# A four-layer graph network on one core: fewer record scatters in the relational attention, other operands for VectorE, weights and copies placed elsewhere

## The edit

- `SHARE` is 2 in place of 4, so 104 scatters leave the relational attention. They go to dense stages: the weight transposes and foldings of layers 1 and 3, the norm and the product of layer 2.
- In `attention` the weight that multiplies the rows is read from PSUM, where ScalarE writes it with an activation of its own, ahead of the one that writes it into the rows. The sums are cleared by a DMA and not by VectorE. In the attention of layer 3 (R == 1) the one-hot matrices are made by 16 operations with a scalar operand for each group, in place of two with broadcast operands.
- In `gather_sum` with `fresh` the placing matrices are made in the same way. In the sort the scan writes to PSUM, and the second order is numbered in two halves.
- The alpha weights by source are looked up in the sort. The records are read back in four pieces at the beginning of the first sum of layer 2, not in its norm.
- `project` in the SAGE layers loads the nodes' own rows in two parts (blocks 0 to 13, then the rest), and ScalarE waits for each part alone.
- The weights of layer 3 are prepared ahead of the first sum of layer 2.

```diff
-SHARE = 4
-ASIDE = {"e0": 26, "s0p": 90, "s1p": 90, "n1": 30, "l1p": 300, "l1d": 38}
+PIECES = 4
+OWN_PARTS = ((0, 2), (2, NI))
+SHARE = 2
+ASIDE = {"e0": 26, "s0p": 90, "s1p": 90, "l1x": 8, "l1f": 10, "n1": 32, "l1p": 300, "l1d": 38, "n2": 30, "l2p": 44, "l3f": 6, "l3w": 4}
...
# sort_edges
+        run = box.ps("run", [P, 512])
...
+                def weigh_types(out):
+                    nc.vector.tensor_scalar(out, t11[:, :], 0.0, alpha[:, 0:1], ALU.is_equal, ALU.mult)
+                    for r in range(1, R11):
+                        nc.vector.tensor_scalar(match[:, :], t11[:, :], float(r), alpha[:, r:r + 1], ALU.is_equal, ALU.mult)
+                        dve.drain()
+                        nc.vector.tensor_tensor(out, out, match[:, :], ALU.add)
+                        dve.drain()
...
-                            nc.vector.tensor_tensor_scan(run[:, a:b], onesw[:, a:b], match[:, a:b], begin, ALU.mult, ALU.add)
+                            nc.vector.tensor_tensor_scan(run[:, 0:b - a], onesw[:, a:b], match[:, a:b], begin, ALU.mult, ALU.add)
                             dve.drain()
-                            nc.vector.copy_predicated(pos[:, a:b], match[:, a:b].bitcast(I32), run[:, a:b])
+                            nc.vector.copy_predicated(pos[:, a:b], match[:, a:b].bitcast(I32), run[:, 0:b - a])
...
-                number(0, CE)
+                number(0, CE // 2)
+                number(CE // 2, CE)
...
+def unpack(nc, records, out, at):
+
+    n = T // PIECES
+    if at == 0:
+        nc.vector.memset(out.local[:, T:T + G], -1.0)
+        nc.vector.memset(out.weight[:, T:T + G], 0.0)
+        nc.vector.memset(out.other[:, T:], 0)
+    nc.vector.tensor_copy(out.other[:, at:at + n], records[:, :, 0])
+    nc.vector.tensor_copy(out.local[:, at:at + n], records[:, :, 1])
+    nc.vector.tensor_copy(out.weight[:, at:at + n], records[:, :, 3].bitcast(F32))
...
# gather_sum, SyncE, then VectorE
+                for q in range(PIECES if unpacked else 0):
+                    if q:
+                        sp.wait_ge(piece_out, q)
+                    sp.dma_start(records[:, :, :], c.rec_src_d[0:P * T, :].rearrange("(p t) f -> p t f", p=P)
+                                 [:, q * (T // PIECES):(q + 1) * (T // PIECES), :]).then_inc(piece_in, 16)
...
-                    nc.vector.tensor_tensor(
-                        place[h][:, :, :], c.iota[:, :].rearrange("p (o n) -> p o n", o=1).broadcast_to([P, G, P]),
-                        rank[:, h, :].rearrange("p (u o) -> p u o", o=1).broadcast_to([P, G, P]),
-                        ALU.is_equal).then_inc(places_made, 1)
+                    for u in range(G):
+                        last = nc.vector.tensor_scalar(place[h][:, u, :], c.iota[:, :], rank[:, h, u:u + 1], None, ALU.is_equal)
+                    last.then_inc(places_made, 1)
...
+                for q in range(PIECES if unpacked else 0):
+                    dve.wait_ge(piece_in, q * 16 + 16)
+                    unpack(nc, records, unpacked, q * (T // PIECES))
+                    dve.drain().then_inc(piece_out, 1)
...
# project, SyncE, then ScalarE
+                for h, (i, e) in enumerate(OWN_PARTS if own else ()):
+                    sp.dma_start(own[1][:, i * U:e * U, :],
+                                 own[0][i * U * P:e * U * P, :].rearrange("(b p) d -> p b d", p=P)).then_inc(own_in[h], 16)
...
+                for h, (first, end) in enumerate(OWN_PARTS):
+                    if own:
+                        act.wait_ge(own_in[h], 16)
+                    with nc.scalar.Fori(first, end) as i:
...
# attention
+        ps_weight = ps_top[:, 3 * P:3 * P + TH].rearrange("p (u h) -> p u h", h=H)
...
+                sp.dma_start(sums[:, :, :], c.zeros[:, :].rearrange("p (o c) -> p o c", o=1)
+                             .broadcast_to([P, NB + 1, ACCW])).then_inc(cleared, 16)
...
                     act.wait_ge(lowered, k + 2)
+                    nc.scalar.activation(ps_weight, below[:, :, :], ACT.Exp).then_inc(weighed, 1)
                     nc.scalar.activation(rows[:, slot * GA:slot * GA + GA, :].rearrange("p u (h c) -> p u h c", h=H)[:, :, :, D1],
                                          below[:, :, :], ACT.Exp).then_inc(weighed, 1)
...
                 def make_hot(k, h):
-                    for u0 in range(0, GA, G):
+                    for u in range(GA if R == 1 else 0):
+                        last = nc.vector.tensor_scalar(hot[h][:, u, :], c.iota[:, :], order.local[:, bass.ds(k * GA + u, 1)], None,
+                                                       ALU.is_equal)
+                    for u0 in range(0, GA if R > 1 else 0, G):
...
-                    dve.wait_ge(weighed, k + 1)
+                    dve.wait_ge(weighed, k * 2 + 2)
                     for q in range(NQ):
                         u0 = slot * GA + q * Q
                         m = rows[:, u0:u0 + Q, :].rearrange("p u (h c) -> p u h c", h=H)
-                        nc.vector.tensor_tensor(m[:, :, :, 0:D1], m[:, :, :, 0:D1], m[:, :, :, D1:C].broadcast_to([P, Q, H, D1]),
+                        w = ps_weight[:, q * Q:q * Q + Q, :].rearrange("p u (h o) -> p u h o", o=1)
+                        nc.vector.tensor_tensor(m[:, :, :, 0:D1], m[:, :, :, 0:D1], w.broadcast_to([P, Q, H, D1]),
                                                 ALU.mult).then_inc(messages, 1)
...
-                nc.vector.memset(sums[:, :, :], 0.0)
...
# layer2
+    normalize(nc, "n2", c, x, acc)
...
+        prepare3()
+        gather_sum(nc, "l2d", c, by_dst, by_dst.rel_other, support_d, acc, D, weighted=True, shift=3, unpacked=by_src)
```

More of the change, by code:

```diff
@@ L105, in _, with sort_edges @@
             nc.vector.tensor_scalar(c.node[:, :], c.diff[:, 0:1], -1.0, None, ALU.mult)
-def sort_edges(nc, c, ends, t8_d, t11_d, rec_d, pads_d, todo_d, by_dst, by_src,
+def sort_edges(nc, c, ends, t8_d, t11_d, alpha_d, rec_d, pads_d, todo_d, by_dst, by_src,
                x, x_d, h0_d, fresh):
@@ L129, in sort_edges @@
         match = box.sb("match", [P, CE])
-        run = box.sb("run", [P, CE])
         pos = box.sb("pos", [P, CE])
@@ L153, in sort_edges @@
         ps_tot = box.ps("ps_tot", [P, 512])[:, 0:NB]
-        ps_low = box.ps("ps_low", [P, 512])[:, 0:NB]
-        ps_nT = box.ps("ps_nT", [P, 512])[0:NB, 0:1]
+        counts = box.ps("counts", [P, 512])
+        ps_low, ps_nT = counts[:, 0:NB], counts[0:NB, 2 * NB:2 * NB + 1]
+        run = box.ps("run", [P, 512])
         ps_ends = box.ps("ps_end", [P, 512])
@@ L174, in sort_edges @@
         guess = box.sb("guess", [P, NB], I32)
+        alpha = box.sb("alpha", [P, R11])
+        alpha_in = box.sem("alpha_in")
         with nc.Block() as block:
@@ L186, in _ @@
                     sp.dma_start(d.rearrange("(p t) f -> p t f", p=P), pads[:, :, :]).then_inc(padded, 16)
+                sp.dma_start(alpha[:, :], alpha_d.rearrange("r o -> o r").broadcast_to([P, R11])).then_inc(alpha_in, 16)
                 for src, dst in node_rows(x_d, x):
@@ L291, in place @@
                     nc.vector.tensor_copy(records[:, :, 2], t8[:, :])
-                    nc.vector.tensor_copy(records[:, :, 3], t11[:, :])
+                    if k == 0:
+                        nc.vector.tensor_copy(records[:, :, 3], t11[:, :])
+                    else:
+                        weigh_types(records[:, :, 3].bitcast(F32))
                     dve.wait_ge(summed, k + 1)
@@ L319, in number @@
                             dve.drain()
-                            nc.vector.tensor_tensor_scan(run[:, a:b], onesw[:, a:b], match[:, a:b], begin, ALU.mult, ALU.add)
+                            nc.vector.tensor_tensor_scan(run[:, 0:b - a], onesw[:, a:b], match[:, a:b], begin, ALU.mult, ALU.add)
                             dve.drain()
-                            nc.vector.copy_predicated(pos[:, a:b], match[:, a:b].bitcast(I32), run[:, a:b])
+                            nc.vector.copy_predicated(pos[:, a:b], match[:, a:b].bitcast(I32), run[:, 0:b - a])
                             if b < CE:
-                                nc.vector.tensor_copy(begin, run[:, b - 1:b])
+                                nc.vector.tensor_copy(begin, run[:, b - a - 1:b - a])
                             dve.drain()
@@ L388, in _ @@
                 tile_buckets(0, by_dst)
+                dve.wait_ge(alpha_in, 16)
                 place(1, todo[:, 0:CE, :])
-                number(0, CE)
+                number(0, CE // 2)
+                number(CE // 2, CE)
                 row(todo[:, 0:EC, 4], P, 0, EC)
@@ L483, with gather_sum @@
     pass
-def gather_sum(nc, tag, c, order, index, table, acc, width, weighted=False, count=False, clear=True, load=(), fresh=None, shift=0):
+def gather_sum(nc, tag, c, order, index, table, acc, width, weighted=False, count=False, clear=True, load=(), fresh=None, shift=0,
+               unpacked=None):
     cols = width + (1 if count else 0)
@@ L513, in gather_sum @@
         got = box.sem("got")
+        if unpacked:
```

(88 more changed lines are left out.)

## What the kernel has to compute

```python
edge_index = jnp.stack([src, dst])
h = jnp.maximum(_layernorm(x), 0.0)
x = x + L0(h, edge_index)      # two SAGE convolutions: mean of the neighbours, two 256x256 products each
h = jnp.maximum(_layernorm(x), 0.0)
x = x + L1(h, edge_type_8)     # 8 relations, 8 heads of 32: softmax over the edges of a dst node
h = jnp.maximum(_layernorm(x), 0.0)
x = x + L2(h, edge_type_11)    # w = alpha[rel]; support = h @ weight
                               # segment_sum(w * support[src], dst) + segment_sum(w * support[dst], src) + bias
h = jnp.maximum(_layernorm(x), 0.0)
x = x + L3(h)                  # graph attention with 2 heads of 64, then a 128x256 product
```

## Where the time went without the edit

| what | value |
|---|---|
| time, median of 3 runs | 9540.3 us (9536.31 to 9543.46) |
| profiled execution, its own time | 9536.19 us |
| its span in the trace | 9534.4 us |
| GpSimd (POOL) busy | 6589.0 us, 69% of the span |
| TensorE (PE) matmul busy | 4706.1 us, 49% |
| VectorE (DVE) busy | 3963.1 us, 42% |
| ScalarE (ACT) busy | 1818.2 us, 19% |

### Profiler output for the unedited kernel

How to read it: one execution, slowest core, us unless ns; L and a number is a source line. 1 busy time by engine, 2 the same in 40 slices (tenths; PEclk the granted TensorE clock), 3 DMA queues, 4 the chain that set the end, 5 groups by cost and what they waited for, 6 DMA issues and landing times. The chain is left out here.

```text
span 9534.4 us, 121953 instructions
## 1 busy us (share of the span) xinstructions
PE 4706.1 (49%) x20884; PEld 3548.1 (37%) x20885; DVE 3963.1 (42%) x12018; ACT 1818.2 (19%) x5072; POOL 6589.0 (69%) x6566
## 2 busy tenths in 40 slices
PE   0000046654655566785555553555555555255554
PEld 0000034443544445343444332444444444244443
DVE  7782045454311113335666665222222221555554
ACT  0000000000100001214555553000000000255552
POOL 2787777777577774677777772677767777277771
PEclk9999987777777777897777776777777777655555
DMA  1001044445333333233333342333343334233333
GB/s 49 2 3 35 2 133 149 151 150 133 113 104 105 104 104 82 101 134 103 101 100 102 99 99 62 103 105 105 105 93 105 105 105 99 70 78 79 77 80 69
DMA packets 432724, 880.93 MB, mean 92 GB/s; under 512 B 147558, under 2 KB 251492, under 8 KB 425444
## 3 DMA queue, kind: packets, MB, share of 16 engines
q0 software_dynamic: 276352, 607.67, 25.0%
q1 hardware_dynamic: 156004, 269.31, 8.3%
HBM read 767.69 MB, written 108.83 MB: 92 GB/s over the span
## 5 line engine op out<-in xcount | busy, mean ns | idle before, releaser
L540 POOL DMA_INDIRECT g_rows<-h,g_idx x1664 | 1638.5, 985 | 560.4 <-issue 506.2
L598 PE MATMUL g_part<-g_rows,g_hot 128*128 128x257 f32 (+1 forms) x3328 | 1225.1, 548 | 902.7 <-DMA g_rows<-h,g_idx 898.9
L598 PEld LDWEIGHTS g_part<-g_rows,g_hot 128*128 128x128 f32 x3328 | 933.8, 288 | 1162.0 <-issue 953.2
L1033 POOL DMA_INDIRECT k_x<-l_rows,l1a_idx x832 | 934.0, 1123 | 268.0 <-issue 251.0
L1033 POOL DMA_INDIRECT k_x<-l_rows,l3a_idx x832 | 837.8, 1007 | 371.5 <-issue 235.9
L211 POOL DMA_INDIRECT rec_dst<-so_rec_ring,so_addr_ring x781 | 825.1, 1056 | 385.8 <-issue 240.0
L540 POOL DMA_INDIRECT l2d_rows<-support,l2d_idx x832 | 788.5, 948 | 386.1 <-issue 252.5
L540 POOL DMA_INDIRECT l2r_rows<-support,l2r_idx x832 | 788.7, 948 | 279.5 <-issue 252.5
L1168 PE MATMUL l1a_part<-k_x,l1a_hot 128*128 128x264 f32 x1664 | 658.0, 520 | 548.9 <-DVEq L1361 352.9
L598 PE MATMUL l2r_part<-l2r_rows,l2r_hot 128*128 128x256 f32 x1664 | 605.8, 543 | 456.3 <-DMA l2r_rows<-support,l2r_idx 456.3
L598 PE MATMUL l2d_part<-l2d_rows,l2d_hot 128*128 128x256 f32 x1664 | 599.8, 539 | 462.4 <-DMA l2d_rows<-support,l2d_idx 462.4
(11 more groups left out here) (416 smaller groups left out, 7965.8 us busy)
## 6 DMA issues: line engine op xcount, KB each, us to landing
g_keyrow<-edge_keys SPq DMA_DIRECT2D x104, 512.0 KB, 3.9
l_rows<-l1p_out SPq DMA_DIRECT2D x49, 1056.0 KB
g_rows<-h,g_idx POOLq DMA_INDIRECT x1664, 2.8
l1a_local_row<-edge_locals SPq DMA_DIRECT2D x52, 512.0 KB
l3a_local_row<-edge_locals SPq DMA_DIRECT2D x52, 512.0 KB
k_x<-l_rows,l1a_idx POOLq DMA_INDIRECT x832
l2d_rows<-support,l2d_idx POOLq DMA_INDIRECT x832, 2.7
l2r_rows<-support,l2r_idx POOLq DMA_INDIRECT x832, 2.7
```

Of the source, the lines that this page charges most:

```text
L540: pool.indirect_dma_start(out=rows[:, j, u, 0:width], out_offset=None, in_=table, in_offset=bass.IndirectOffsetOnAxis(ap=idx[:, j, u:u + 1 ...
L598: nc.tensor.matmul(flat(part[:, bass.ds(buckets[u] % RUNS, 1), 0:cols]), hot[:, j, u, :], rows[:, j, u, 0:cols], start=False, stop=True, s ...
L1033: pool.indirect_dma_start(out=rows[:, slot * GA + u, :], out_offset=None, in_=table, in_offset=bass.IndirectOffsetOnAxis(ap=idx[:, j, u:u ...
```

## Timing with the edit

Run time went down by 2.4%.

The changed kernel takes 9304.6 us (median of 4 runs, 9303.9 to 9305.2) against 9538.3 us of the kernel before beside it: a ratio of 0.9756, 95% interval 0.9739 to 0.9773, so 2.4% faster. The profiled execution took 9305.23 us, its span is 9303.5 us.

A forecast was written before the change was run, and what follows sets the result against it. The prediction took GpSimd's issue of indirect DMAs to bound the sort, gathers and both attentions. Gains of 140 + 30 + 40 + 20 + 40, less 10, made 260 us and 9280 us, range 9170 to 9400.

The forecast's parts named there:

- The sum: Whole kernel: 140 + 30 + 40 + 20 + 40 - 10 = 260 us faster, giving 9280 us.
- The scatters that leave the relational attention: Relational attention: two scatters fewer save 2.6 us a group, and quicker gathers add part of a 175 ns excess.
- The size of that cap: Relational attention: VectorE's 175 us wait for rows, 3.4 a group, caps the gain; second Exp takes back 0.4; 140 us taken.
- Sort: Sort: some 70 us lost to VectorE's big scans and copies; shorter pieces and PSUM should return 30 us.
- First gather: First gather: its half of the 985 ns mean is some 60 us above 948 ns; 40 us taken.
- SAGE: SAGE products: ScalarE waits 81 us before the first block; two-part loading gains 30 us there, 10 in the second layer.
- Attention of layer 3: Attention of layer 3: issue gets 20 us faster; VectorE's 2.8 us more work a group fits its wait of 4.4.
- the clearing of the sums: Both attentions: clearing by DMA was taken as nothing.
- Dense stages: Dense stages: moved scatters hide behind dense work, except about 10 us in the short weight stages.
- The way to the other side: Attentions, dense stages: VectorE's chain stretches over 4 us a group, 104 scatters show 130 us; about 9600 us, slower 0.03.

## Review

### Why the sum was right and some of its terms were not

**Main cause.** The kernel got 2.4% faster because GpSimd's queue of indirect DMAs, which bounded the sort, the first gather and the relational attention, got faster or shorter; 188 of the 231 us lie in these three stages. In the sort and the first gather (94 us) the number of issues is the same and each became quicker, because VectorE's long operations beside them were cut in two or took a form with one tensor input. In the relational attention (95 us) a gather fell from 1123 to 992 ns and two scatters a group left, and either of the two alone gives the whole gain.

**The sum.** 260 us were forecast and 234 measured (9538.3 to 9304.6 us). The terms missed by -45 us (relational attention), -13 (SAGE) and +22 (sort), so the total is closer than its parts partly by luck, and the 20 us of the attention of layer 3 are luck altogether.

**The scatters that leave the relational attention.** The forecast let two scatters fewer save 2.6 us in each group of 16 tiles, with the quicker gather beside them, under a cap by VectorE. The cap was the right idea, and it makes the two parts (fewer scatters, weights read from PSUM) interchangeable. With the 104 scatters put back alone the stage took 1426 us, with the old weighing put back alone 1412, with both 1517 (1423 with all of the change, 1518 before). Either part alone takes GpSimd off the path; the second finds nothing left. The move of the scatters, taken out of the full change, is worth 3 us there and costs 10 in the dense stages that took them in.

**The size of that cap: 140 us forecast, 95 measured.** Two numbers of it were off. The forecast counted VectorE's whole wait for gathered rows, 175 us, as 3.4 us a group; 20 of them (10.07 and 10.10) fell before the first two groups, where the row buffers are still being filled and where VectorE's clearing of the sums held up one gather for 10.6 us, and 3.1 a group were left. And it took the second Exp as 0.4 us a group, its length; VectorE's wait for ScalarE grew from 10.7 to 59.4 us, 0.9 a group. With gathered rows no longer late, ScalarE came last: with only one Exp again VectorE still waited 48 us for it. The time between groups fell from 27.9 to 26.2 us (means of groups 3 to 49), where 140 us over 52 groups would have made it 25.2.

**Sort: 30 us forecast, 52 measured.** The mechanism was right, and the lost issues had been counted (54 scatters in 100 us where 80 fit); the share of the 70 us that would come back was guessed too low. All of that window came back, to 80. It was the halves: with the scan's result in SBUF, numbering 782 columns at once in place of 391 (a scan of 1847 ns for 1032, a predicated copy of 1028 for 612) took the sort from 1181 to 1234 us. Which of the shortened operations counts, no run parts. The PSUM operand is worth 6.

**First gather: 40 us forecast, 42 measured.** Right in size and cause. With the old form of the placing operations put back the stage took 1123.5 us, before 1125.9.

**SAGE: 40 us forecast, 27 measured.** The step that failed is that ScalarE's 81 us of waiting for the nodes' own rows in the first product could fall by 30. It fell to 67 us; the gain of 13 is of the size of ScalarE's work on the 14 of 49 blocks that it can now do before the second load has landed. With one load again the wait is 80 us and the two products are back at their old lengths.

**Attention of layer 3: 20 us forecast, 20 measured, but not for the reason given.** The forecast had GpSimd's queue pace this stage, so that quicker issues would shorten it. GpSimd's queue did fill 20.6 of the 20.8 us of a group before, and it needed 41 us less after (837.8 + 235.9 before, 800.9 + 231.6 after, 19.9 a group), but the time between groups stayed at 20.8 us, and the gain lies at the two ends: 6 us until the second group and 13 in the last two groups. ScalarE's copies set the pace between, now just behind GpSimd's queue: without the copies of zeros the groups came every 20.15 us, and the stage took 1099 us (1127 with them). The runs do not part ScalarE's own queue from its round trip with TensorE. The weight in PSUM with its own Exp costs 7 us here: with the old weighing the stage took 1120. VectorE's added work was about 1 us a group (its busy time without the clearing rose from 562 to 612 us in 52 groups), not the 2.8 forecast.

The 6 us at the start go with the clearing of the sums, which the forecast took as nothing. No run puts the old clearing back, but the traces show it. Before, VectorE cleared them with a memset of 11 us, and the gather that GpSimd issued under it took 10.7 us:

```profile
8261.85 11.06 DVE L1373 MEMSET k_acc<- 128x13200 f32 x1 [2.69 <-issue]
8263.52 10.74 POOL L1033 DMA_INDIRECT k_x<-l_rows,l3a_idx  x1 [0.30 <-issue]
```

With the DMA that gather took 0.94 us, and the second group's rows were weighed 71 to 73 us after the stage's start in the changed kernel and in each run with the old weighing or the old one-hot form, before 78.4. The 13 us at the end stay in all these runs too; their cause is open.

**Dense stages.** Ten microseconds more were forecast for the scatters moved into short weight stages, and 10 is what they cost the dense stages of layer 2 and the weights of layer 3 (174.5 us with them, 164.8 without).

**The way to the other side.** The forecast's case for a slower kernel, a VectorE chain stretched by over 4 us a group and 130 us of scatters in full in the dense stages, had both mechanisms right in sign and far too large: VectorE waits 0.9 us a group more for ScalarE, and the scatters cost 10 us.

The Trainium skill, "SBUF — State Buffer", section "Who interferes with whom", says that a VectorE instruction with two SBUF inputs contends with a GpSimd instruction that reads SBUF, and that one with at most one SBUF input, outside the modes that use both ports, does not. The traces agree for the weighing: with 1.22 us for it and 2 scatters a group either way, the gather takes 1111 ns with the weight in SBUF and 992 ns with it in PSUM. They do not agree for the memset above, which has no input at all and yet went with a gather of 10.7 us; there the measurement decides.

### What to carry to other kernels

Before two remedies for the same queue are added up, ask what comes next behind it: here it was 1.7 us a group away, and one remedy filled that. The second should then be left out where it costs something, as the moved scatters did (10 us) and the PSUM weight with its second Exp (11 and 7 us in the two attentions). Or its cost is taken off the path: with TensorE and not VectorE waiting for the second Exp the relational attention took 1404.5 us, less than with the old weighing (1412.4). To find the next bound, look for the engine that starts the awaited work without idle time of its own: VectorE's row named an Exp of 0.4 us, but the copies in front of it were what had to be shortened.

### What the runs showed of the hardware that was not expected

- In the sort GpSimd's issue suffered from the length of VectorE's operations more than from their share of the time. A scan of 1847 ns (and a predicated copy of 1028) left 54 or 55 issues in 100 us, a scan of 1032 ns (and a copy of 612) with the same operands in SBUF 79, though they run twice as often. That a 1.22 us operation does slow the gathers of the attention shows that the length of the scan alone does not tell the two cases apart; why is open.
- In the first gather 8 VectorE operations of 304 to 309 ns with a scalar operand disturb GpSimd less than one of 1230 ns with two tensors (a gather takes 958 ns and 982 ns, means over both SAGE gathers), although they keep VectorE 40% longer.
- A VectorE memset of 128x13200 held up GpSimd's issue: the fourth gather of each attention, issued 1.7 and 1.8 us after the memset began, took 10.7 and 10.6 us. The third, issued 0.4 and 0.6 us after its beginning, took 0.94 us.
- Clearing the sums with a DMA of 6.6 MB took 29.5 us to land, and VectorE waited 31 us for the first row of local numbers, whose DMA was issued behind it, against 11 us of VectorE's own clearing before. In the relational attention this came out even: before, VectorE waited 20 us for gathered rows at that place, and with the stage's two other edits put back it took 1517 us, before 1518.
